# Moving the statistics and scales of later batches behind the first tile's maxima in a fused attention and expert kernel

## The chip, the cores and the metric

The kernel runs on one core of one Trainium2 chip. The metric is the device time of one execution in microseconds. Times inside an execution come from one profiled execution, counted from the start of its span.

## What is computed

The input x is 4 batches of 512 tokens with 128 features, float32. The reference, cut to what matters:

```python
def reference(x, ctx, mask, Wq, bq, Wk, bk, Wv, bv, Wo, bo, router_w, router_b, w1, w2):
    n = layernorm(x)                               # per token, over 128 features
    q, k, v = n @ Wq + bq, ctx @ Wk + bk, ctx @ Wv + bv   # 16 heads of 8, 77 keys per batch
    w = softmax(where(mask, -inf, q k^T / sqrt(8)))
    x = x + (w @ v) @ Wo + bo
    m = layernorm(x)
    probs = softmax(m @ router_w + router_b)       # 8 experts and one "identity" choice
    top_v, top_i = top_k(probs, 2)
    gates = sum(one_hot(top_i) * top_v)
    y = [gelu(m @ w1[e]) @ w2[e] for e in range(8)]
    return x + sum(gates[e] * y[e]) + gates[8] * m
```

## The kernel before

A tile is 128 tokens, so a batch is 4 tiles and there are 16 tiles. The program has three parts. The start loads inputs, normalises batch 0 and builds keys and values. The attention part runs over the 16 tiles and, behind them, routes finished batches and sends their rows to the experts' regions in memory (`slots`). The expert part runs over 39 blocks of rows, and a short end adds pairs of results and stores them.

Nothing schedules the work: each engine has its own program, written out by hand, and runs it in order. Semaphores join the engines. So an instruction that waits holds back all that stands behind it on its engine.

What one tile of the attention part is, engine by engine (n is the batch, t the tile in it, i the tile's number):

- PE `scores` (L791) multiplies queries and keys into four banks `ps_s`, in two halves.
- DVE `less_max` (L1084, L1088) takes each half's maxima `mx` and writes `sc`, the scores less their maxima: 4 instructions.
- ACT takes the exponential `ex` of `sc` (L673), one instruction.
- PE `attend` transposes `ex` in three pieces (L815) into the banks `ps_t`, ACT copies each piece to `exT` (`ex_t`, L560), and PE multiplies `exT` with the values `vbd` into `ps_av` (L824), 10 products.
- DVE `weigh` (L1105, L1106) divides by the sums and writes `av`. PE transposes `av` (`attn_t`, L799), ACT copies it to `avT`, PE projects it (L803). DVE `residual` adds the input (with `bo` added in advance, `xb_sb`).

These steps of different tiles overlap: in the program for tile i stand `scores` and `less_max` of tile i, `attend` and `weigh` of tile i-1, and `attn_t` and `residual` of tile i-2.

Each batch also needs its normalised input as the queries' source. That takes: DVE `stats1(b)` (L994, L997: 4 BN_STATS and 4 BN_AGGR, mean and variance of 4 tiles), ACT `seeds` (L570, L572: a first value for the scale), DVE `refine1` (L1002 to L1009: `veps`, `nt`, `nt`, `rstd`, `shift`, the last of which signals `shift1_ready`), ACT `store_xn` (L578: 4 instructions that write `xn_sb`), PE `fill_xn` (L753: 4 transposes), ACT's copy to `xnT`, and at tile 3 PE `fill_q` (L759) and ACT `store_q` for the next batch's queries.

Before the change DVE runs `stats1(1)` and `stats1(2)` right behind the values, ahead of the first tile's maxima, and `stats1(3)` in tile 2. `refine1` for batches 1 and 2 stands behind the first tile's maxima, ahead of `spread_v` (L1161, three instructions that put the expanded values into the layout `vbd`, the third from ACT's copy `vtail`). ACT makes the seeds of batches 1 and 2 ahead of its copy to `vtail`, and runs `store_xn(1)` in tile 0, behind that tile's `ex` and ahead of the copies `exT` of tile 0. In the first tile PE runs `expand_v` (L774) between two groups of `keep_warm` matmuls (L730), of 6 and of 8; these multiply a constant and their results are not used.

On POOL meanwhile run a MEMSET of `vbd`, two more MEMSETs, and `xb` (L460), four TENSOR_TENSOR of 128x512 that write `xb_sb`. DVE's instruction L1172, behind `spread_v`, completes `padrows`, which SP's queue waits for before it fills `slots` with padding.

## Time and profile before

| | us |
|---|---|
| median of 3 runs | 231.11 |
| lowest and highest of them | 230.93, 231.69 |
| the profiled execution's own time | 231.04 |
| its span | 229.1 |
| from the span's start to the first tile's maxima | 16.49 |
| to the maxima of tile 4 (first of batch 1) | 45.15 |
| to the first multiplication of the expert part | 134.36 |

The time of an execution is 1.9 us more than its span. In the rows below, a timeline row gives the start, the time from the start of the first to the end of the last instruction of a merged group, engine, line, operation, output and input. In brackets behind it is how long the engine had been idle and what ended the wait. Two instructions of an engine overlap by some 0.08 us, so intervals are taken from start to start.

### The profile page before, as it was taken

To read this page: it belongs to the slowest core of one execution; us is meant where nothing else is said; L and a number is where in the kernel's file an instruction comes from. 1 tells how busy PE (TensorE), PEld (TensorE's weight loads), DVE (VectorE), ACT (ScalarE), POOL (GpSimd) and SP (SyncE) were. 2 spreads that over 40 slices of the span, in tenths; PEclk is the share of its full clock that TensorE was granted. 3 is DMA by queue.
4 is the path that set the end of the run, shared out by engine and by line. 5 is a ranking of instruction groups with operands and counts; after the bars stand their busy time and mean duration, and the time that the engine had idled before them with its cause. 6 is when DMAs were issued, how large, how long until landed. Compare 5 with 4: busy or idle time off the path is not lost.

```text
span 229.1 us, 5292 instructions
## 1 busy us (share of the span) xinstructions
PE 190.9 (83%) x1499; PEld 162.4 (71%) x1500; DVE 154.7 (68%) x522; ACT 101.6 (44%) x211; POOL 102.3 (45%) x147
## 2 busy tenths in 40 slices
PE   7897598979998999999783597999999999999200
PEld 2454587858877887778772266889999999999200
DVE  3699849797889788988968755644555455454145
ACT  2522645757866786568674222223323323323000
POOL 7269201000206760576067762887445545555400
PEclk9999679999999999999997589999999999999855
DMA  3607699999920100010011231122222222210098
GB/s 102 186 0 310 225 322 353 294 375 379 373 74 32 43 10 3 19 50 13 1 33 43 75 82 48 48 60 70 66 76 54 69 64 69 58 49 4 3 292 257
DMA packets 23589, 26.83 MB, mean 117 GB/s; under 512 B 3591, under 2 KB 15936, under 8 KB 23567
## 3 DMA queue, kind: packets, MB, share of 16 engines
q1 hardware_dynamic: 20719, 22.70, 31.4%
q0 software_dynamic: 2272, 3.75, 5.2%
q8 instruction: 11, 0.18, 0.3%
q10 hardware_dynamic: 576, 0.11, 0.2%
q14 instruction: 11, 0.09, 0.1%
HBM read 10.54 MB, written 16.95 MB: 120 GB/s over the span
## 4 chain that ended last, share of the span: by engine, by line
PE 55%; DVE 26%; ACT 6%; DMA 5%; issue 4%; DVEq 1%; SPq 1%; POOL 1%; POOLq 0%
PE ps_s L948 14%; PE ps_av L824 11%; PE ps_av L957 7%; PE ps_o L957 7%; PE ps_t L815 5%; DVE sc L1088 5%; DVE mx L1084 4%; DMA pair_sb<-pairs 3%; PE ps_s L730 2%; ACT ex L673 2%; ACT xn_sb L578 2%; DMA ctx_sb<-in_ctx 2%; PE ps_t L939 2%; PE ps_s L791 2%; PE ps_t L759 1%
## 5 line engine op out<-in xcount | busy, mean ns | idle before, releaser
L528 POOL DMA_INDIRECT pairs<-yg,xg x39 | 38.3, 981 | 34.9 <-DVE yg L1273 27.1
L709 ACT ACTIVATE hT<-ps_s 128x512 f32<-128x512 f32 x39 | 23.3, 598 | 58.7 <-PE ps_s L948 55.4
L486 POOL DMA_INDIRECT slots<-rows,slot x32 | 31.6, 987 | 32.8 <-issue 32.8
L948 PE MATMUL ps_s<-xgT,w_now 128*128 128x128 f32 x312 | 42.0, 278 | 2.4 <-DVE xgT L1259 2.4
L824 PE MATMUL ps_av<-vbd,exT 128*128 128x99 f32 x320 | 40.9, 283 | 0.0
L824 PEld LDWEIGHTS ps_av<-vbd,exT 128*128 128x128 f32 x320 | 39.7, 201 | 1.4 <-issue 1.4
L948 PEld LDWEIGHTS ps_s<-xgT,w_now 128*128 128x128 f32 x312 | 37.9, 192 | 3.8 <-DVE xgT L1259 3.6
L1266 DVE COPY w_now<-w_sb 128x512 f32 x39 | 18.4, 472 | 19.8 <-issue 15.3
L815 PE MATMUL ps_t<-ident,ex 128*128 128x128 f32 x160 | 24.2, 283 | 4.5 <-ACT exT L560 3.7
L1084 DVE TENSOR_REDUCE mx<-ps_s 128x8 f32<-128x616 f32 x32 | 25.3, 790 | 2.9 <-PE ps_s L791 2.9
L1088 DVE TENSOR_TENSOR sc<-ps_s,mx 128x616 f32<-128x616 f32 x32 | 25.6, 800 | 1.1
L560 ACT COPY exT<-ps_t 128x384 f32<-128x384 f32 (+1 forms) x48 | 23.9, 514 | 3.1 <-PE ps_t L815 1.3
L673 ACT ACTIVATE ex<-sc 128x1232 f32<-128x1232 f32 x16 | 19.7, 1230 | 9.8 <-DVE sc L1088 9.7
L815 PEld LDWEIGHTS ps_t<-ident,ex 128*128 128x128 f32 x160 | 17.6, 142 | 6.9 <-ACT exT L560 4.0
L443 POOL TENSOR_TENSOR kbd<-kT,hm 128x308 f32<-128x308 f32 x4 | 2.8, 702 | 42.8 <-PE ps_s L791 37.6
L957 PE MATMUL ps_av<-w_sb,hT 128*128 x160 | 21.8, 279 | 0.0
L957 PE MATMUL ps_o<-w_sb,hT 128*128 x152 | 20.2, 276 | 0.0
L957 PEld LDWEIGHTS ps_av<-w_sb,hT 128*128 128x128 f32 x160 | 19.5, 191 | 0.2
L957 PEld LDWEIGHTS ps_o<-w_sb,hT 128*128 128x128 f32 x152 | 18.5, 192 | 0.0
L791 PE MATMUL ps_s<-kbd,qT 32*128 32x308 f32 x128 | 14.5, 469 | 0.3 <-issue 0.2
L1273 DVE TENSOR_SCALAR yg<-ps_av,xg 128x128 f32<-128x128 f32 x20 | 7.0, 350 | 10.0 <-PE ps_av L957 10.0
L730 PE MATMUL ps_s<-warm 128*128 128x512 bf16 x35 | 12.2, 510 | 1.5 <-DVE warm L1020 1.5
(173 smaller groups left out, 249.7 us busy)
## 6 DMA issues: line engine op xcount, KB each, us to landing
slots<-padrows SPq DMA_DIRECT2D x24, 260.0 KB, 5.4
slots<-padrows SPq DMA_DIRECT2D x8, 325.0 KB, 7.1
xg<-slots SPq DMA_DIRECT2D x39, 65.0 KB, 1.8
pairs<-zeros SPq DMA_DIRECT2D x4, 512.0 KB, 4.6
w_sb<-in_L_ffn_w SPq DMA_DIRECT2D x1, 2048.0 KB, 9.7
pair_sb<-pairs SPq DMA_DIRECT2D x3, 512.0 KB, 4.8
x_sb<-in_x SPq DMA_DIRECT2D x4, 256.0 KB, 6.5
out<-x_sb SPq DMA_DIRECT2D x3, 256.0 KB, 2.9
```

What stands on the lines that cost most here:

```text
L486: pool.indirect_dma_start(slots, bass.IndirectOffsetOnAxis(ap=slot[b][:, t, c:c + 1], axis=0), rows[:, t, :], None, bounds_check=ROWS - 1, ...
L528: pool.indirect_dma_start(pairs, bass.IndirectOffsetOnAxis(ap=xg[:, u, D + 1:D + 2].bitcast(U32), axis=0), yg[:, u % 4, :], None, bounds_c ...
L560: act.copy(dst, src).then_inc(t_used, 1)
L673: act.activation(ex[:, t % 2, 0:HK], sc[:, t % 2, :], ACT.Exp).then_inc(ex_ready, 1)
L709: act.activation(hT[:, u % 2, :], ps_h[u % 2], ACT.Gelu).then_inc(h_used, 1)
L791: m = pe.matmul(ps_s[:, g, 0:GK], qT[r, P * t:P * (t + 1)], kbd[r, :, :].rearrange("p h k -> p (h k)"), start=True, stop=True)
L815: m = pe.transpose(ps_t[bank][:, P * (c - a):P * (c - a + 1)], ex[:, par, P * c:P * (c + 1)], ident[:, :])
L824: m = pe.matmul(ps_av[:, (DH + 1) * head0[c]:(DH + 1) * head0[c] + VC], exT[:, par, P * c:P * (c + 1)], v, start=c == 0, stop=c == NCH - 1 ...
L948: m = pe.matmul(ps_h[par][:, P * c:P * (c + 1)], w1_now[:, par, P * c:P * (c + 1)], xgT[:, par, :], start=True, stop=True)
L957: m = pe.matmul(ps_y[par], hT[:, par, P * c:P * (c + 1)], w2_sb[:, bass.ds(e + P * c, D)], start=c == 0, stop=c == FC - 1)
L1084: link(dve.tensor_reduce(m, s, AX.X, ALU.max))
L1088: dve.tensor_tensor(o.rearrange("p (g h k) -> p g h k", g=2, k=NK), s, m.rearrange("p (g h) -> p g h", g=2).unsqueeze(3) .to_broadcast([P, ...
```

## The change

- DVE: `stats1(1)`, `stats1(2)` and `stats1(3)` now stand in tiles 1, 2 and 3, each behind the tile's maxima. `refine1` is done for batch 1 alone at the end of tile 1, and for batches 2 and 3 together in tile 3, where batch 3's stood.
- DVE: the first tile's maxima follow the values directly, and `spread_v` and L1172 follow the maxima.
- ACT: the seeds of batch 1 are made in tile 1 behind its `ex`, those of batches 2 and 3 in tile 3. `store_xn(1)` stands in tile 2, behind the copies `exT` of tile 1 and ahead of tile 2's `ex`. The copy to `xnT` moves from tile 2 to tile 3.
- PE: `fill_xn` for batch 1 stands one tile later. Of the 14 `keep_warm` matmuls of tile 0, 4 are left, behind `expand_v`.
- The table of bank numbers follows the order, so the pieces of tile 1 use the other one of the two `ps_t` banks.

```diff
@@ table of banks
-            if t == 1 and n < B - 1:
+            if t == (2 if n == 0 else 1) and n < B - 1:
                 add_fills(("xn", n + 1))
@@ ACT
-            act.wait_ge(stats1_ready, B - 1)
-            seeds(seed1[:, TT:NT - TT], mv1[:, TT:NT - TT, 1], 2, seed1_ready)
             copy_fill(PRE_V, vtail[:, :], ps_t[PRE_V % 2][:, 0:2 * VB])
@@
-                if t == 2 and kind != "last":
+                if t == (3 if kind == "first" else 2) and kind != "last":
                     number, bank = fill("xn", n + 1)
                     copy_fill(number, xnT[:, :], ps_t[bank][:, :])
@@
+                if t == 2 and kind == "first":
+                    act.wait_ge(shift1_ready, 2)
+                    store_xn(1)
                 act.wait_ge(s_used, i * 2 + 2)
                 act.activation(ex[:, t % 2, 0:HK], sc[:, t % 2, :], ACT.Exp).then_inc(ex_ready, 1)
@@
+                if t == 1 and kind == "first":
+                    act.wait_ge(stats1_ready, 2)
+                    seeds(seed1[:, TT:2 * TT], mv1[:, TT:2 * TT, 1], 2, seed1_ready)
                 if t == 3 and kind == "first":
                     act.wait_ge(stats1_ready, B)
-                    seeds(seed1[:, NT - TT:NT], mv1[:, NT - TT:NT, 1], 3, seed1_ready)
-                if t == 0 and kind != "last":
-                    act.wait_ge(shift1_ready, 2 if kind == "first" else 3)
+                    seeds(seed1[:, 2 * TT:NT], mv1[:, 2 * TT:NT, 1], 3, seed1_ready)
+                if t == 0 and kind == "mid":
+                    act.wait_ge(shift1_ready, 3)
                     store_xn(n + 1)
@@ PE
                 if t == 0 and kind == "first":
-                    keep_warm(ps_t[PRE_Q % 2][:, :], 6)
                     expand_v()
-                    keep_warm(ps_t[PRE_Q % 2][:, :], 8)
+                    keep_warm(ps_t[PRE_Q % 2][:, :], 4)
@@
-                if t == 1 and kind != "last":
+                if t == (2 if kind == "first" else 1) and kind != "last":
                     fill_xn(*fill("xn", n + 1), n + 2)
@@ DVE
-            for b in range(1, B - 1):
-                stats1(b)
@@
                 if t == 0 and kind == "first":
-                    refine1(slice(TT, NT - TT), 2)
                     spread_v()
@@
-                if t == 2 and kind == "first":
-                    stats1(B - 1)
+                if t >= 1 and kind == "first":
+                    stats1(t)
@@
+                if t == 1 and kind == "first":
+                    refine1(slice(TT, 2 * TT), 2)
@@
                 if t == 3 and kind == "first":
                     router_constants()
-                    refine1(slice(NT - TT, NT), 3)
+                    refine1(slice(2 * TT, NT), 3)
```

In the blocks of instructions below, line numbers of the changed kernel differ by a few: L1085 and L1089 there are L1084 and L1088 of the kernel before.

On DVE, from the last maxima's subtraction of tile 0 to the first maxima of tile 1, before:

```order
L1088 TENSOR_TENSOR sc<-ps_s,mx 128x616
L1002 TENSOR_SCALAR veps<-mv 128x8
L1004 TENSOR_TENSOR nt<-seed 128x8
L1005 SCALAR_TENSOR_TENSOR nt<-nt,veps 128x8
L1007 SCALAR_TENSOR_TENSOR rstd<-nt,seed 128x8
L1009 SCALAR_TENSOR_TENSOR shift<-mv,rstd 128x8
L1161 TENSOR_TENSOR vbd<-ps_av,headrow 128x4x4x27
L1161 TENSOR_TENSOR vbd<-ps_o,headrow 128x4x4x27
L1161 TENSOR_TENSOR vbd<-vtail,headrow 128x4x2x27
L1172 TENSOR_SCALAR padrows<-dest 128x5
L1084 TENSOR_REDUCE mx<-ps_s 128x8
```

The same place and what follows in the changed kernel, to the division of tile 0:

```order
L1089 TENSOR_TENSOR sc<-ps_s,mx 128x616
L1162 TENSOR_TENSOR vbd<-ps_av,headrow 128x4x4x27
L1162 TENSOR_TENSOR vbd<-ps_o,headrow 128x4x4x27
L1162 TENSOR_TENSOR vbd<-vtail,headrow 128x4x2x27
L1172 TENSOR_SCALAR padrows<-dest 128x5
L1085 TENSOR_REDUCE mx<-ps_s 128x8
L1089 TENSOR_TENSOR sc<-ps_s,mx 128x616
L1085 TENSOR_REDUCE mx<-ps_s 128x8
L1089 TENSOR_TENSOR sc<-ps_s,mx 128x616
L997 BN_STATS st<-x_sb 128x6 x4
L1000 BN_AGGR mv<-st 128x2 x4
L1106 RECIPROCAL rsum<-ps_av 128x16
```

The five instructions of `refine1` are gone from between `sc` and `vbd`, and one batch's statistics stand between tile 1's maxima and tile 0's division.

On ACT, from the queries of batch 0 to the copies of tile 0, before:

```order
L565 ACTIVATE qT<-ps_t,bqs_sb 128x512
L570 ACTIVATE seed<-mv,eps_sb 128x8
L572 ACTIVATE seed<-seed 128x8
L560 COPY vtail<-ps_t 128x216
L673 ACTIVATE ex<-sc 128x1232
L578 ACTIVATE xn_sb<-x_sb,shift,rstd 128x128 x4
L560 COPY exT<-ps_t 128x384
```

And in the changed kernel, to the seeds of batch 1:

```order
L565 ACTIVATE qT<-ps_t,bqs_sb 128x512
L560 COPY vtail<-ps_t 128x216
L674 ACTIVATE ex<-sc 128x1232
L560 COPY exT<-ps_t 128x384
L560 COPY exT<-ps_t 128x512
L560 COPY exT<-ps_t 128x384
L674 ACTIVATE ex<-sc 128x1232
L570 ACTIVATE seed<-mv,eps_sb 128x4
L572 ACTIVATE seed<-seed 128x4
```

The copies `exT` of tile 0 now follow its `ex` directly. `xn_sb` and its wait for `shift` have left tile 0.

On PE, around the first tile, before:

```order
L730 MATMUL ps_t<-warm 128x512 x8
L791 MATMUL ps_s<-kbd,qT 128x308 x4
L815 MATMUL ps_t<-ident,ex 128x128 x10
L824 MATMUL ps_av<-vbd,exT 128x99 x10
L753 MATMUL ps_t<-ident,xn_sb 128x128 x4
L791 MATMUL ps_s<-kbd,qT 128x308 x4
```

And in the changed kernel (its L734, L795, L819 and L828 are the lines above):

```order
L734 MATMUL ps_t<-warm 128x512 x4
L795 MATMUL ps_s<-kbd,qT 128x308 x4
L819 MATMUL ps_t<-ident,ex 128x128 x10
L828 MATMUL ps_av<-vbd,exT 128x99 x10
L795 MATMUL ps_s<-kbd,qT 128x308 x4
L803 MATMUL ps_o<-ident,av 128x128
```

The four transposes of `xn_sb` no longer stand between tile 0's products and tile 2's scores.

## Rows read from the trace of the kernel before

**Rows 1.** The page: granted TensorE clock in 40 slices, and shares of the chain.

```profile
PEclk9999679999999999999997589999999999999855
...
PE 55%; DVE 26%; ACT 6%; DMA 5%; issue 4%; DVEq 1%; SPq 1%; POOL 1%; POOLq 0%
```

**Rows 2.** The chain of waits, 16 to 27 us: start us, us, what.

```profile
23.66 1.65 ACT xn_sb L578 x4
```

**Rows 3.** Timeline of DVE, 13 to 25 us: start us, us, what, idle before.

```profile
16.49 0.77 DVE L1084 TENSOR_REDUCE mx<-ps_s 128x8 f32<-128x616 f32 x1
...
18.83 0.80 DVE L1088 TENSOR_TENSOR sc<-ps_s,mx 128x616 f32<-128x616 f32 x1
...
20.78 1.19 DVE L1004 TENSOR_TENSOR nt<-seed 128x8 f32<-128x8 f32 x1
...
23.55 0.59 DVE L1161 TENSOR_TENSOR vbd<-ps_av,headrow 128x432 f32<-128x432 f32 x1
...
24.58 0.37 DVE L1161 TENSOR_TENSOR vbd<-vtail,headrow 128x216 f32<-128x216 f32 x1
...
24.94 0.79 DVE L1084 TENSOR_REDUCE mx<-ps_s 128x8 f32<-128x616 f32 x1
```

**Rows 4.** Timeline of POOL, the same columns, 14 to 23 us.

```profile
14.27 2.52 POOL L450 MEMSET vbd<- 128x2880 f32 x1 [0.89 <-DVE v_sb L1057]
...
18.22 4.94 POOL L460 TENSOR_TENSOR xb_sb<-x_sb,bo_sb 128x512 f32<-128x512 f32 x4
```

**Rows 5.** Timeline of DVE, tiles 1 to 4 (28 to 46 us).

```profile
30.88 0.26 DVE L1105 RECIPROCAL rsum<-ps_av 128x16 f32<-128x16 f32 x1 [2.78 <-PE ps_av L824]
...
32.43 0.80 DVE L1084 TENSOR_REDUCE mx<-ps_s 128x8 f32<-128x616 f32 x1 [0.97 <-PE ps_s L791]
...
35.52 0.86 DVE L994 BATCH_NORM_STATS2 st<-x_sb 128x6 f32<-128x128 f32 x4
...
36.71 0.26 DVE L1096 TENSOR_TENSOR base_sb<-ps_o,xb_sb 128x128 f32<-128x128 f32 x1
...
37.43 0.23 DVE L1105 RECIPROCAL rsum<-ps_av 128x16 f32<-128x16 f32 x1
...
37.90 0.79 DVE L1084 TENSOR_REDUCE mx<-ps_s 128x8 f32<-128x616 f32 x1
...
42.91 0.26 DVE L1105 RECIPROCAL rsum<-ps_av 128x16 f32<-128x16 f32 x1 [1.11 <-PE ps_av L824]
...
44.27 0.17 DVE L1002 TENSOR_SCALAR veps<-mv 128x4 f32<-128x4 f32 x1
...
45.15 0.79 DVE L1084 TENSOR_REDUCE mx<-ps_s 128x8 f32<-128x616 f32 x1
```

**Rows 6.** Timeline of PE, 13 to 37 us.

```profile
13.86 0.80 PE L791 MATMUL ps_s<-kbd,qT 32*128 32x308 f32 x8 [0.18 <-issue]
...
15.90 1.04 PE L774 MATMUL ps_av<-v_sb,repeat 77*128 77x108 f32 x8
...
25.72 0.90 PE L815 MATMUL ps_t<-ident,ex 128*128 128x128 f32 x3 [3.73 <-ACT exT L560]
26.41 4.43 PE L824 MATMUL ps_av<-vbd,exT 128*128 128x99 f32 x20
...
31.59 0.80 PE L791 MATMUL ps_s<-kbd,qT 32*128 32x308 f32 x8
...
33.94 2.37 PE L824 MATMUL ps_av<-vbd,exT 128*128 128x99 f32 x20
```

**Rows 7.** Timeline of ACT, 19 to 44 us.

```profile
19.73 1.23 ACT L673 ACTIVATE ex<-sc 128x1232 f32<-128x1232 f32 x1 [1.07 <-DVE sc L1088]
```

**Rows 8.** Windows: stretch, length, busy us (instructions) by engine, clock, DMA.

```profile
24.00:25.00 1.00, 0.00 (x0) 0.00 (x0) 1.00 (x5) 1.00 (x4) 0.18 (x2) 0.84 0.10 37
36.00:38.00 2.00, 1.04 (x11) 0.46 (x10) 1.86 (x12) 0.87 (x1) 0.70 (x1) 1.00 1.01 343
```

**Rows 9.** Timeline of PE where the expert part begins.

```profile
128.49 5.28 PE L730 MATMUL ps_s<-warm 128*128 128x512 bf16 x12
```

More of the change, by code:

```diff
@@ L1012, in refine1 @@
             def refine1(tiles, count):
-                dve.wait_ge(stats1_ready, (1, B - 1, B)[count - 1])
+                dve.wait_ge(stats1_ready, (1, 2, B)[count - 1])
                 refine(mv1, veps1, seed1, nt1, rstd1, shift1, tiles, seed1_ready, count, shift1_ready)
```

## The prediction

> **What bounds the kernel now.** I read the page first. Its chain of waits lies on PE for 55% and on DVE for 26% of the span, with 5% on transfers and 4% on issue, so time won early in the attention part should reach the end [rows 1]. The clock row shows two dips inside the work: slices 5 and 6 (23 to 34 us), and slices 21 to 23, between attention and experts. The first lies where the change works.
>
> The chain between 16 and 27 us goes from DVE's `shift` over ACT's `xn_sb` at 23.66 [rows 2]. ACT has `store_xn(1)` queued ahead of tile 0's copies `exT`, and PE waits 3.73 us for such a copy, until 25.72 [rows 6]. So the first tile's attention waits for the normalisation of batch 1, which nothing needs until batch 1 begins. The timeline of DVE shows why that is so late: an `nt` of 128x8 takes 1.19 us there [rows 3], while its relative `veps` takes 0.17 us later [rows 5]. It stands beside POOL's four `xb` instructions, 4.94 us from 18.22, or 1.235 each [rows 4]. Three DVE instructions of `refine1` in a row last as long as one `xb` each. PE's idleness costs again: the clock, at 2.4 GHz before, falls in the window of 24 to 25 us (mean 0.84 of full) with PE idle since about 22 [rows 8], and the products of tile 0 take 4.43 us for what takes 2.37 in the next tile [rows 6]. DVE waits 2.78 us for them [rows 5].
>
> **The change part by part.** The maxima of DVE carry the sum, since in the changed order DVE is the engine that is waited for in tiles 0 to 3. I follow their starts, which are 16.49, 24.94, 32.43, 37.90 and 45.15 for tiles 0 to 4 now [rows 3, 5].
>
> Tile 0 starts earlier. Two batches of statistics go from ahead of it, 2 x 1.19 (one batch is 35.52 to 36.71 [rows 5]) = 2.38 us. That would put the maxima at 14.11, but the scores start at 13.86 [rows 6], and where DVE waits for scores the maxima start 0.84 after them (31.59 to 32.43 [rows 5, 6]). So they start at 14.70: gain 1.79.
>
> `refine1` goes from tile 0. A tile's maxima and subtractions take 3.09 (32.43 to 35.52 [rows 5]), so `refine1` fills 19.58 to 23.55 now [rows 3]: gain 3.97.
>
> `spread_v` and L1172 now fall beside `xb`. Today they take 1.39 (23.55 to 24.94 [rows 3]), with POOL done. Changed, they begin at 14.70 + 3.09 = 17.79. The first two read one operand in PSUM and one in SBUF; the subtraction `sc` at 18.83 is the same kind, ran beside `xb` and kept its 0.80 [rows 3, 4]. They end at 18.82 (1.03, from 23.55 to 24.58). The third reads `vtail` and `headrow`, both in SBUF, like `nt`, and the first `xb` holds it until 18.22 + 1.235 = 19.46. L1172 is a TENSOR_SCALAR from SBUF to SBUF; its nearest rows are `nt`, held, and the `veps` ahead of it, which ended at 20.75 just before `nt` started at 20.78 [rows 3]. I take it as held by the second `xb`, so tile 1's maxima start at 20.75. That is 2.96 in place of 1.39: loss 1.57. The bounds are 0.3 (neither held) and 4.0 (each held one `xb` longer than I take it).
>
> The Trainium skill (SBUF — State Buffer, section "Who interferes with whom") says that a VectorE instruction with two SBUF inputs contends with a GpSimd instruction that reads SBUF, and that TENSOR_SCALAR contends when it runs in a two-port mode. By that rule the maxima of tile 0 beside POOL's MEMSETs (from 14.27 [rows 4]) are free, and it speaks against this change, which moves two instructions under `xb`: the 1.57 above. By the rule's other half the first to start holds the pair, so the third `spread_v` could hold up the second `xb` and L1172 would wait 0.3 longer, for 225.3 in all. I keep 20.75.
>
> Tile 1 is where the second half of the gain lies. Now it takes 7.49 (24.94 to 32.43), two waits for PE in it. Changed, it is the maxima 3.09, `stats1(1)` 1.19, the division `weigh` 0.47 (37.43 to 37.90) and `refine1` 0.88 (44.27 to 45.15) [rows 5], in all 5.63, if nothing is late: gain 1.86. I looked at each:
> - Tile 0's `ex` starts 1.79 earlier, at 17.94, and ends at 19.17 [rows 7]. Before it ACT must copy `vtail`. From `expand_v` at 15.90 [rows 6] to the time when ACT idles for `sc` (19.73 - 1.07 [rows 7]) that took at most 2.76; it now starts at 14.6, behind the scores, since the 6 `keep_warm` are gone, so it is done by 17.4.
> - Without `store_xn` the copies follow, and tile 0's products end some 3.9 after `ex` (tile 1: 31.59 + 0.80 to 33.94 + 2.37 [rows 6]), at about 23.1. DVE asks for them at 20.75 + 3.09 + 1.19 = 25.03.
> - `refine1` needs ACT's seeds. These follow tile 1's `ex`, which starts at about 23.9 and lasts 1.23 [rows 7]; two small instructions later `nt` can go at 25.7, when DVE reaches it too. A tie.
>
> Tiles 2 and 3. Tile 2 holds one batch of statistics before and after, so it stays at 5.47 (32.43 to 37.90). ACT's `store_xn(1)`, 1.65 [rows 2], stands ahead of tile 2's `ex` now. It starts behind tile 1's copies, at about 27.9, and ends at 29.5, when `sc` of tile 2 is done too (26.4 + 3.1). The `ex` is needed at 31.9, so the cover is about 1 us. PE's `fill_xn` follows at 29.5 and delays tile 3's scores to 30.2, wanted by DVE from 31.8 on. Tile 3 gets a batch of statistics that it had not. DVE waits there 1.11 us for PE [rows 5], so its 1.19 costs nothing: maxima 3.09 + statistics 1.19 + residual 0.72 = 5.00 against PE's 5.01 (37.90 to 42.91). Tile 3 stays at 7.25, and one `refine1` for two batches is as many instructions as one for one.
>
> The removed `keep_warm` are 10 matmuls in tile 0. PE is then busy with `expand_v`, 4 of them and the scores until about 19. The longest holes I find are 1 us each, around 23.7 and 25. Where PE was busy 1.04 of 2 us (36 to 38 us) the clock stayed at 1.00 [rows 8]. So I take full clock, and the saved slow products are already in tile 1's 1.86. SP's padding starts 4 us earlier with L1172; POOL's queue keeps its order.
>
> Sum: 1.79 + 3.97 - 1.57 + 1.86 = **6.05 us**. Tile 4's maxima start at 39.1 in place of 45.15. The profiled execution took 231.04, 0.07 below the median, which changes nothing. 231.04 - 6.05 = **225.0**.
>
> **The rivals.**
> - L1172 is not held. Then tile 1's maxima start at 19.6, 1.2 earlier: **223.8**. Its columns are 5, and no row has this form beside `xb`. Chance 0.16.
> - The third `spread_v` and L1172 are each held one `xb` more: 1.24 later, **226.2**. Against it: three held instructions in a row took one `xb` each. Chance 0.10.
> - The clock falls once, near 25 us. PE's busy time from 23.1 to 25.5 is only the scores. Then tile 1's products take 2.06 more, the other PE work of that tile up to 1 more, and tile 3's maxima are some 2.7 late: **227.7**. Against it: before the fall at 24.7 PE had been idle for 2.7 us in one piece. Chance 0.13.
> - **Slower than before.** The same fall, but the clock stays at 1.2 GHz for tiles 1 to 3. Each tile then costs about 3 us (2.06 in the products, 1 in transposes, scores and projection), 9 in all: 225.0 + 9 = **234.0**. It is slower than before once more than two tiles run so. For it: only 4 `keep_warm` stand in the tile and DVE is the bound, so PE has a hole in each tile. Against it: the clock came back within 7 us of falling, with such work. Chance 0.04.
> - The clock in front of the experts comes back at another moment. 12 `keep_warm` fill 128.49 to 133.77 at 1.2 GHz [rows 9], with the return in slice 23. At half clock 3 us of work take the place of 1.5, so a return 3 us earlier or later gives or costs 1.5. **223.5 to 226.5**. Chance 0.06.
> - The gain is not passed on (a late `store_xn` or transfer eats over half of it): **228 to 231**. Chance 0.03.
>
> **How the numbers follow.** The forecast of 225.0 (224.5 to 225.5) has 0.48. A measurement of this kernel tells 0.3%, 0.7 us, from no change. Only the fourth case and a corner of the last are not faster by that: faster 0.95, same 0.01, slower 0.04. The range runs from 223.3, with L1172 not held and a little of the clock's earlier return, to 227.8, with the clock's fall; it leaves out the fourth case, the last, and edges, about 0.1 to 0.15.
>
> **What would show it.** In the changed profile: maxima of tile 0 at 14.7; the third `vbd` instruction held to 19.5 and L1172 to 20.7; no PE wait of more than 1.5 us before tile 1 is done; granted clock 1.00 from 20 to 40 us and products of tile 0 in 2.4; maxima of tiles 1, 2, 3, 4 at 20.8, 26.4, 31.9, 39.1; no wait for PE ahead of tile 2's division (the 1.11 gone); from tile 4 on the same intervals as now. It is wrong if the clock dips between 20 and 35 us, if DVE shows a wait for `seed` or for `av` in tiles 1 to 3, or if the experts begin less than 5 us earlier.

## The result and the profile after

| | before | changed |
|---|---|---|
| median of 4 runs, us | 231.4 | 225.44 |
| lowest and highest | 230.93, 231.89 | 224.73, 226.67 |
| the profiled execution's own time | 231.04 | 225.15 |
| its span | 229.1 | 223.1 |

The ratio is 0.9748, with a 95% interval of 0.9698 to 0.9798. The forecast was 225.0, and the profiled execution gained 5.89 us where 6.05 were forecast. Part of that agreement is luck, as the rows show.

The page of the changed kernel, its span, the granted clock in 40 slices and the shares of the chain, answers to [rows 1]:

```profile
span 223.1 us, 5270 instructions
...
PEclk9999999999999999999995699999999999999955
...
PE 53%; DVE 28%; ACT 7%; issue 5%; DMA 4%; DVEq 1%; POOL 1%; SPq 0%; POOLq 0%
```

The first dip, in slices 5 and 6, is gone. The second one, between attention and experts, is still there, in slices 25 and 26 (22 to 24 before). The chain lies a little less on PE and a little more on DVE.

The timeline of DVE in the changed kernel, tiles 0 to 4 (start, time, line, operation, output and input, idle before), answers to [rows 3] and [rows 5]:

```profile
14.08 0.86 DVE L1060 TENSOR_SCALAR v_sb<-v_sb,validT 77x128 f32<-77x128 f32 x4
15.40 0.80 DVE L1085 TENSOR_REDUCE mx<-ps_s 128x8 f32<-128x616 f32 x1 [0.46 <-PE ps_s L795]
...
18.49 0.60 DVE L1162 TENSOR_TENSOR vbd<-ps_av,headrow 128x432 f32<-128x432 f32 x1
...
19.52 0.94 DVE L1162 TENSOR_TENSOR vbd<-vtail,headrow 128x216 f32<-128x216 f32 x1
20.38 1.23 DVE L1172 TENSOR_SCALAR padrows<-dest 128x5 int32<-128x5 int32 x1
21.53 0.79 DVE L1085 TENSOR_REDUCE mx<-ps_s 128x8 f32<-128x616 f32 x1
...
26.98 0.16 DVE L1007 TENSOR_TENSOR nt<-seed 128x4 f32<-128x4 f32 x1 [0.55 <-ACT seed L572]
...
27.65 0.79 DVE L1085 TENSOR_REDUCE mx<-ps_s 128x8 f32<-128x616 f32 x1
...
33.10 0.79 DVE L1085 TENSOR_REDUCE mx<-ps_s 128x8 f32<-128x616 f32 x1
...
38.12 0.26 DVE L1106 RECIPROCAL rsum<-ps_av 128x16 f32<-128x16 f32 x1
...
40.37 0.79 DVE L1085 TENSOR_REDUCE mx<-ps_s 128x8 f32<-128x616 f32 x1
```

Two rows of the kernel before that these are compared with, the group of value instructions and the instruction of `padrows`:

```profile
13.35 0.86 DVE L1057 TENSOR_SCALAR v_sb<-v_sb,validT 77x128 f32<-77x128 f32 x4
...
24.87 0.16 DVE L1172 TENSOR_SCALAR padrows<-dest 128x5 int32<-128x5 int32 x1
```

The reader should see four things. The third `vbd` instruction takes 0.94 in place of 0.37, and the instruction of `padrows` 1.23 in place of 0.16: these are the two that the change put beside POOL's `xb`. The first one, whose first operand is in PSUM, takes 0.60, against 0.59. There is no wait for PE any more ahead of the divisions (38.12 has no bracket, where [rows 5] have 1.11). But `nt` at 26.98 waits 0.55 for ACT's seed.

The timeline of PE in the same stretch, answering to [rows 6], with the transposes and products of tile 0 and the wait for `av` in tile 3:

```profile
19.95 1.66 PE L819 MATMUL ps_t<-ident,ex 128*128 128x128 f32 x10 [0.54 <-ACT ex L674]
21.45 2.37 PE L828 MATMUL ps_av<-vbd,exT 128*128 128x99 f32 x20
...
33.24 0.33 PE L803 MATMUL ps_o<-ident,av 128*128 128x128 f32 x1 [1.51 <-DVE av L1107]
```

The transposes of tile 0 run in one piece, without the 3.73 us wait in the middle, and the products take 2.37 in place of 4.43.

**Where the 5.89 us came from.** The start of DVE's last group of value instructions (13.35 before, 14.08 after, L1057 and L1060) is a mark ahead of everything that the change touches. Counted from it, tile by tile:

| DVE, us | before | changed | difference | forecast |
|---|---|---|---|---|
| mark to tile 0's maxima | 3.14 | 1.32 | -1.82 | -1.79 |
| tile 0 | 8.45 | 6.13 | -2.32 | -2.40 |
| tile 1 | 7.49 | 6.12 | -1.37 | -1.86 |
| tile 2 | 5.47 | 5.45 | -0.02 | 0 |
| tile 3 | 7.25 | 7.27 | +0.02 | 0 |
| sum, mark to tile 4's maxima | 31.80 | 26.29 | -5.51 | -6.05 |

The row of tile 1 needs a warning: the 7.49 of the kernel before holds the stretch at half clock, and in another profile with the same instructions up to there it was 6.37. Against that one tile 1 gains 0.25 and the sum is 4.45.

The mark itself came 0.73 later, so tile 4 starts 4.78 earlier (45.15 to 40.37). The rest was won at the second dip of the clock. The windows over it in the kernel before (stretch, length, busy us and instructions of PE, its weight loads, DVE, ACT and POOL, granted clock, DMA share, GB/s):

```profile
124.00:132.00 8.00, 4.70 (x14) 2.08 (x15) 6.16 (x43) 2.55 (x7) 6.17 (x7) 0.50 0.23 64
132.00:134.00 2.00, 2.00 (x7) 0.77 (x5) 0.43 (x1) 0.00 (x0) 1.39 (x3) 0.52 0.40 83
```

The same windows over the dip in the changed kernel:

```profile
116.00:124.00 8.00, 1.61 (x10) 1.09 (x12) 6.75 (x51) 2.58 (x12) 5.95 (x7) 0.51 0.14 46
126.00:128.00 2.00, 1.99 (x10) 0.83 (x7) 0.89 (x5) 0.00 (x0) 1.39 (x3) 0.91 0.37 91
```

The `keep_warm` matmuls and the first multiplication there, in the changed kernel (the first answers to [rows 9]):

```profile
124.11 3.66 PE L734 MATMUL ps_s<-warm 128*128 128x512 bf16 x11 [0.24 <-issue]
...
128.26 1.16 PE L951 MATMUL ps_s<-xgT,w_now 128*128 128x128 f32 x8 [0.27 <-DVE xgT L1261]
```

In both, the clock is at 1.2 GHz for about 10 us. But the `keep_warm` matmuls ahead of the experts start at 128.49 and 124.11, and the clock was back only at the end of the first group and in the middle of the second. So the first multiplication of the experts moved from 134.36 to 128.26, by 6.10, 1.3 more than tile 4. Some 0.2 of it was lost again up to the end.

### The profile page after: what moved, and what is told of

Read it like the earlier page. It is cut to its first block, busy times and chain, and to the rows that moved or that the text cites. A ratio compares the mean times of both kernels' runs of the same rounds, so it can differ in the third digit from the quotient of the medians.

```text
span 223.1 us, 5270 instructions
## 1 busy us (share of the span) xinstructions
PE 186.2 (83%) x1487; PEld 159.2 (71%) x1490; DVE 153.0 (69%) x522; ACT 101.5 (45%) x211; POOL 102.6 (46%) x147
## 3 DMA queue, kind: packets, MB, share of 16 engines
q0 software_dynamic: 2272, 3.75, 5.4%
## 4 chain that ended last, share of the span: by engine, by line
PE 53%; DVE 28%; ACT 7%; issue 5%; DMA 4%; DVEq 1%; POOL 1%; SPq 0%; POOLq 0%
PE ps_s L951 15%; PE ps_av L828 8%; PE ps_av L960 7%; PE ps_o L960 7%; DVE sc L1089 6%; DVE mx L1085 6%; PE ps_t L819 4%; PE ps_s L734 3%; ACT ex L674 3%; DMA pair_sb<-pairs 3%; ACT xn_sb L578 2%; PE ps_t L942 2%; PE ps_s L795 2%; PE ps_t L763 1%; PE ps_o L807 1%
## 5 line engine op out<-in xcount | busy, mean ns | idle before, releaser
L828 PE MATMUL ps_av<-vbd,exT 128*128 128x99 f32 x320 | 38.8, 274 | 0.0
L828 PEld LDWEIGHTS ps_av<-vbd,exT 128*128 128x128 f32 x320 | 37.6, 192 | 1.4 <-issue 1.4
L1085 DVE TENSOR_REDUCE mx<-ps_s 128x8 f32<-128x616 f32 x32 | 25.3, 790 | 2.4 <-PE ps_s L795 2.4
L1089 DVE TENSOR_TENSOR sc<-ps_s,mx 128x616 f32<-128x616 f32 x32 | 25.6, 799 | 1.1
L819 PE MATMUL ps_t<-ident,ex 128*128 128x128 f32 x160 | 23.9, 280 | 1.2 <-ACT ex L674 1.1
L819 PEld LDWEIGHTS ps_t<-ident,ex 128*128 128x128 f32 x160 | 17.3, 141 | 3.6 <-ACT ex L674 1.7
L795 PE MATMUL ps_s<-kbd,qT 32*128 32x308 f32 x128 | 15.3, 469 | 0.5 <-DVE sc L1089 0.2
L734 PE MATMUL ps_s<-warm 128*128 128x512 bf16 x34 | 11.8, 508 | 1.8 <-DVE warm L1023 1.5
```

What stands on the lines that cost most here:

```text
L795: m = pe.matmul(ps_s[:, g, 0:GK], qT[r, P * t:P * (t + 1)], kbd[r, :, :].rearrange("p h k -> p (h k)"), start=True, stop=True)
L819: m = pe.transpose(ps_t[bank][:, P * (c - a):P * (c - a + 1)], ex[:, par, P * c:P * (c + 1)], ident[:, :])
L828: m = pe.matmul(ps_av[:, (DH + 1) * head0[c]:(DH + 1) * head0[c] + VC], exT[:, par, P * c:P * (c + 1)], v, start=c == 0, stop=c == NCH - 1 ...
L1085: link(dve.tensor_reduce(m, s, AX.X, ALU.max))
L1089: dve.tensor_tensor(o.rearrange("p (g h k) -> p g h k", g=2, k=NK), s, m.rearrange("p (g h) -> p g h", g=2).unsqueeze(3) .to_broadcast([P, ...
```

## The experiments

Each kernel was run 4 to 10 times, beside the kernel before. Since the mark moves between executions (13.35 to 14.59), I give from each profile the time from the mark to the maxima of tile 4. In the changed kernel it repeats closely: 26.29 and, run again, 26.30. In the kernel before it does not: it was 31.80 in the first profile and 30.74 in the one with the warm tail, which differs only in instructions far behind tile 4. So a gain counted from 31.80 may hold up to 1.1 us of chance. The next column goes from the maxima of tile 4 to the first multiplication of the experts.

| kernel | mark to tile 4 | tile 4 to experts | median us | before beside it | ratio, interval |
|---|---|---|---|---|---|
| before | 31.80 | 89.21 | 231.4 | | |
| changed | 26.29 | 87.89 | 225.44 | 231.4 | 0.9748, 0.9698 to 0.9798 |
| changed, again | 26.30 | 88.11 | 225.66 | 231.0 | 0.9793, 0.9727 to 0.9859 |
| changed, `xb` late | 24.75 | 87.93 | 222.92 | 231.0 | 0.9678, 0.9605 to 0.9752 |
| before, `xb` late | 26.23 | 88.19 | 225.14 | 231.0 | 0.9759, 0.9696 to 0.9823 |
| changed, `xb` in halves | 25.21 | 87.98 | 224.55 | 231.0 | 0.9739, 0.9677 to 0.9802 |
| changed, 14 `keep_warm` | 26.29 | 88.09 | 225.0 | 231.06 | 0.9740, 0.9702 to 0.9779 |
| changed, 0 `keep_warm` | 26.30 | 89.20 | 225.88 | 231.06 | 0.9767, 0.9727 to 0.9806 |
| changed, warm tail | 26.31 | 87.85 | 224.87 | 231.06 | 0.9730, 0.9700 to 0.9760 |
| changed, `xb` late, warm tail | 24.68 | 87.79 | 223.05 | 231.06 | 0.9642, 0.9612 to 0.9673 |
| before, ACT's part alone | 28.03 | 89.70 | 229.03 | 231.17 | 0.9920, 0.9881 to 0.9959 |
| before, DVE's part alone | 32.31 | 89.22 | 231.77 | 231.14 | 1.0051, 1.0019 to 1.0082 |
| changed, statistics ahead | 25.86 | 87.89 | 224.49 | 231.17 | 0.9730, 0.9663 to 0.9797 |
| before, warm tail | 30.74 | 87.78 | 229.72 | 231.17 | 0.9951, 0.9908 to 0.9994 |

The column from tile 4 to the experts shows something that no experiment was made for. Leave out the three kernels with a warm tail. In the three profiles in which the clock had fallen during tiles 0 to 3 (before, DVE's part alone, 0 `keep_warm`), the `keep_warm` matmuls ahead of the experts took 4.90 to 5.28 and the experts began 89.2 behind tile 4. In the eight others those matmuls took 3.66 to 4.02, and in seven of them the experts began 87.9 to 88.2 behind tile 4 (in ACT's part alone the clock fell in tile 5). So the 1.3 us went with the first dip, which the change removed, and may not be chance. With one profile of each kernel that is a pattern and not a cause shown.

My theory: POOL's `xb` instructions hold DVE's instructions that take two operands, or a TENSOR_SCALAR, from SBUF; in the kernel before this falls on `refine1`, and behind it ACT's copies and PE's products of the first tile wait and the clock falls. Its rivals: DVE is slowed by the transfers that run at the time, the order alone is what counts, or the clock or the `keep_warm` matmuls are.

### The changed kernel again

> The changed kernel once more, beside its variants. Expected: the maxima of tile 1 some 6.1 us behind those of tile 0 (15.40 to 21.53 in its first profile), tile 2 and later 4.8 to 5.5 us earlier than in the kernel before, and 225 to 226 us. What the first profile leaves open: its scores started 0.72 us later than in the kernel before, and its half-clock stretch in front of the experts was shorter. If both are chance, they differ again here; if they belong to the change, they repeat.

The interval from the maxima of tile 0 to those of tile 1 was 6.13, as in the first profile. The mark stood at 14.15. It is not a matter of the change: in the kernels made from the one before, with the same instructions up to there, it stood at 13.35 in the first profile and between 14.13 and 14.18 in four others. So the 0.73 that the changed kernel seemed to lose at the start is the kernel before starting early that time; in the other profiles of the changed kernel and its variants the mark stood between 13.39 and 14.59. The shorter stretch in front of the experts did repeat: `keep_warm` took 3.93 for 11 records, and the experts began 88.11 behind tile 4. By the expectation, that speaks for its belonging to the change.

### POOL's xb behind L1172

```diff
             pool.wait_ge(ld_small, 16 * 4)
+            pool.wait_ge(pads_ready, 2)
             for b in range(B):
                 xb(b)
```

In the changed kernel:

> The changed kernel with POOL's four xb instructions behind padrows (they wait for DVE's L1172). Theory, the third spread_v and L1172 are held by xb: they then take 0.37 and 0.16 again, tile 1's maxima come 1.65 us earlier (4.5 us behind tile 0's in place of 6.1), tile 0's products are just in time, and the total is about 1.6 us shorter than the changed kernel. Rival, they are slow because the transfers of the pairs' zeros run then (DMA share 1.0): they stay at 0.94 and 1.23 and the time stays. L1172 itself no longer waits for anything else, so the padding in memory starts earlier too.

The timeline of DVE and of POOL in this kernel:

```profile
18.84 0.37 DVE L1163 TENSOR_TENSOR vbd<-vtail,headrow 128x216 f32<-128x216 f32 x1
19.12 0.16 DVE L1173 TENSOR_SCALAR padrows<-dest 128x5 int32<-128x5 int32 x1
19.20 0.79 DVE L1086 TENSOR_REDUCE mx<-ps_s 128x8 f32<-128x616 f32 x1
```

```profile
19.43 4.96 POOL L460 TENSOR_TENSOR xb_sb<-x_sb,bo_sb 128x512 f32<-128x512 f32 x4 [1.13 <-issue]
```

The two instructions take 0.37 and 0.16 again, and tile 0 takes 4.48 in place of 6.13: 1.65 less, the number expected. The transfers ran all the same (DMA share 1.00 from 18.8 to 19.3 us, while the two instructions ran), so they are not the cause. The `xb` instructions now run beside tile 1, where nearly all of DVE's instructions keep their times; only `veps` is held, 0.48 at 23.94.

In the kernel before, with the same line:

> The kernel before with the same single edit: POOL's xb behind L1172. Theory, refine1 is held by xb: its five instructions take 0.9 us in place of 4.0, tile 1's maxima start at about 21.9 in place of 24.94, tile 0's products run at full clock from about 23.3, tile 2's maxima come about 5 us earlier (27.2 in place of 32.43), and the total is about 5 us shorter: 226 us, nearly what the whole change gives. Rival, the order of the work is what counts and the holding costs only its 3.1 us or less: 228 us or more.

```profile
20.38 0.16 DVE L1003 TENSOR_SCALAR veps<-mv 128x8 f32<-128x8 f32 x1
20.57 0.17 DVE L1005 TENSOR_TENSOR nt<-seed 128x8 f32<-128x8 f32 x1
...
22.66 0.79 DVE L1085 TENSOR_REDUCE mx<-ps_s 128x8 f32<-128x616 f32 x1
...
26.53 0.26 DVE L1106 RECIPROCAL rsum<-ps_av 128x16 f32<-128x16 f32 x1 [0.71 <-PE ps_av L825]
```

```profile
23.73 0.55 PE L816 MATMUL ps_t<-ident,ex 128*128 128x128 f32 x3 [0.92 <-ACT exT L561]
24.12 2.37 PE L825 MATMUL ps_av<-vbd,exT 128*128 128x99 f32 x20
```

`refine1`'s instructions take 0.16 and 0.17 in place of 1.2, with a DMA share of 1.03 from 20 to 22 us. PE waits 0.92 for the copy in place of 3.73, the clock does not fall, the products take 2.37. One line on POOL, with the old order everywhere else, gives 5.57 us to tile 4 and a median of 225.14, as much as the whole change (5.51 and 225.44). So what the change won is mostly what the held instructions had cost, with the waits of ACT and PE and the half clock that hung on them.

### The xb instructions in halves

```diff
-                pool.tensor_tensor(o, v, bo_sb[...].to_broadcast([P, TT, D]),
-                                   ALU.add).then_inc(xb_ready, 1)
+                for h in range(2):
+                    i = pool.tensor_tensor(o[:, 2 * h:2 * h + 2], v[:, 2 * h:2 * h + 2],
+                                           bo_sb[...].to_broadcast([P, 2, D]), ALU.add)
+                i.then_inc(xb_ready, 1)
```

> The changed kernel with each xb as two instructions of 256 columns (eight of about 0.62 us in all). Theory, a held DVE instruction waits for the end of the one POOL instruction that runs: the third spread_v and L1172 together last about 1.2 us less at most and 0.6 on average, tile 1's maxima start 0.6 to 1.2 us earlier, total 0.6 to 1.2 us shorter. Rival, POOL's stream as a whole is what slows DVE: they last as long as before (0.94 and 1.23) and the time stays.

```profile
19.43 0.39 DVE L1164 TENSOR_TENSOR vbd<-vtail,headrow 128x216 f32<-128x216 f32 x1
19.75 0.70 DVE L1174 TENSOR_SCALAR padrows<-dest 128x5 int32<-128x5 int32 x1
20.36 0.78 DVE L1087 TENSOR_REDUCE mx<-ps_s 128x8 f32<-128x616 f32 x1
```

```profile
18.85 5.67 POOL L461 TENSOR_TENSOR xb_sb<-x_sb,bo_sb 128x256 f32<-128x256 f32 x8
```

L1172's counterpart is held for 0.70 in place of 1.23, about one instruction of the now eight (5.67 in all, 0.71 each). By that count the second of them ends at about 20.27, and the held one ends at 20.45, its own 0.16 behind. So a held instruction lasts to the end of the POOL instruction that runs, not of POOL's stream. Tile 4 comes 1.08 earlier.

### The keep_warm matmuls of tile 0

```diff
-                    expand_v()
-                    keep_warm(ps_t[PRE_Q % 2][:, :], 4)
+                    keep_warm(ps_t[PRE_Q % 2][:, :], 6)
+                    expand_v()
+                    keep_warm(ps_t[PRE_Q % 2][:, :], 8)
```

> The changed kernel with the 14 keep_warm matmuls of tile 0 back (6 ahead of expand_v, 8 behind it). Theory, their removal is neither gain nor loss: expand_v ends 1.4 us later, so vtail and tile 0's ex and products come about 1 us later, but DVE asks for these products 2 us after they are ready (23.8 against 25.8 in the changed kernel), so tile 2's maxima stay where they are, 12.3 us behind those of tile 0, and the time is the same within 0.3 us. Rival, the removal was part of the gain: about 1 us longer.

Tile 4 stood at 26.29 from the mark, the same to 0.01. Without any of them (only `expand_v()` left):

> The changed kernel with none of the keep_warm matmuls of tile 0. Theory: the clock is held by the real work, granted 1.00 from 16 to 40 us, and the time is the same within 0.3 us. Rival: with PE idle between expand_v and tile 1's scores and again behind ex, the clock falls between 18 and 26 us, the products of tile 0 or 1 take 4.4 in place of 2.37, and the time is 1 to 3 us longer.

A window of that kernel, and PE's products of tile 0:

```profile
20.00:24.00 4.00, 4.00 (x24) 3.88 (x23) 3.93 (x6) 1.54 (x3) 4.00 (x6) 0.59 1.02 404
```

```profile
21.77 3.10 PE L828 MATMUL ps_av<-vbd,exT 128*128 128x99 f32 x20
```

Both expectations hold a part. The clock did fall, as the rival said: 0.59 from 20 to 24 us, and the products took 3.10. Up to tile 4 it cost nothing, 26.30 from the mark, since the products end at 24.87 and DVE asks for them at 25.50. But the whole execution was not free of it: the experts began 89.20 behind tile 4, 1.1 later than with 14 `keep_warm`, and the median is 225.88 against 225.0. The intervals of the two kernels overlap, so whether the 4 `keep_warm` that the change left are worth something there stays open.

### Warm matmuls between attention and experts

```diff
             logits(TAIL)
+            keep_warm(ps_s[:, 3, :], 6)
             ranks(TAIL)
+            keep_warm(ps_s[:, 3, :], 3)
             fill_x2n(NR - 1)
             logits(NR - 1)
+            keep_warm(ps_s[:, 3, :], 9)
             ranks(NR - 1)
```

> The changed kernel with keep_warm matmuls where PE waits between attention and experts: 6 ahead of the ranks of tiles 12 to 14, 3 behind them, 9 ahead of the ranks of tile 15. Theory, about 1 us of each run's time is the half clock there, and its moment of return is what makes runs differ by 1.9 us: the clock stays at 1.00 from 116 to 130 us, the 12 keep_warm ahead of the experts take 2.6 in place of 3.7 to 5.3, the first multiplication comes 0.3 to 1.6 earlier, the median falls by 0.3 to 1 us and the spread of the runs halves. Rival, PE reaches the real work of that stretch later, since it runs the added matmuls in order: the time grows by up to 1 us.

```profile
123.69 2.75 PE L734 MATMUL ps_s<-warm 128*128 128x512 bf16 x12
127.19 0.30 PE L945 MATMUL ps_t<-ident,xg 128*128 128x128 f32 x1 [0.75 <-DMA xg<-slots]
...
128.20 1.13 PE L954 MATMUL ps_s<-xgT,w_now 128*128 128x128 f32 x8
```

The clock stayed at 1.00 from 116 to 130 us and the last 12 `keep_warm` took 2.75. Yet the first multiplication came at 128.20, against 128.26 in the changed kernel: PE now waits there for the rows `xg` (0.75 at 127.19). The six runs span 224.66 to 225.41, 0.75 us, where the eight of the changed kernel span 224.73 to 227.25, 2.5 us. The median fell by 0.6 to 0.8. That the clock has to do with the spread shows in those eight runs: the four with a mean clock of 0.951 to 0.953 took 224.73 to 225.63, the four with 0.926 to 0.940 took 225.70 to 227.25. That it is this dip's return is not shown. Without a warm tail, four runs with 14 `keep_warm` lay within 0.6 us and so did four with the statistics ahead, while with it the changed kernel with `xb` late spread by 1.7 and the kernel before by 3.3. The same in the kernel before:

> The kernel before with the same keep_warm matmuls between attention and experts. Theory: the changed kernel's first profile won 1.3 us in this stretch only because its clock came back earlier; it is not part of the change. With these matmuls the clock stays at 1.00 in the kernel before too, its keep_warm ahead of the experts take 2.7 in place of 5.3, and it gains 0.5 to 1.6 us: about 230. If it gains nothing, the stretch had no such cost, and the 1.3 us came from the change.

Its last 12 took 2.75 too, and the median fell from 231.17 to 229.72, by 1.45. By the medians this stretch cost the kernel before more than the changed one, which fits the 1.3 us. It does not show, as I had expected to read from it, that they are no part of the change. Its spread did not shrink (227.71 to 231.05). In this profile the first dip differed as well: tile 4 stood at 30.74 from the mark, 1.06 less than in the first profile of the kernel before, and all of it in tile 1 (6.37 in place of 7.49). The clock fell at about 26.7 and was back at about 30.1, 12.5 and 16.0 behind the mark, in place of 11.3 and 18.2, and the products for which DVE waits took 3.75 in place of 4.43. So the kernel before has a second place where the clock's moment counts.

In the profile of the changed kernel with the warm tail the clock fell once near the place where I had put a rival:

```profile
26.00:30.00 4.00, 3.62 (x21) 3.62 (x22) 3.25 (x10) 3.04 (x9) 0.00 (x0) 0.65 0.94 344
```

```profile
28.45 3.42 PE L828 MATMUL ps_av<-vbd,exT 128*128 128x99 f32 x20
...
33.23 0.33 PE L803 MATMUL ps_o<-ident,av 128*128 128x128 f32 x1 [0.19 <-DVE av L1110]
```

The products of tile 1 took 3.42, and PE waited 0.19 for `av` ahead of 33.23, in place of 1.51 ahead of 33.24. They ended at 31.87, and DVE divides at 32.62. Tile 3 started at the same distance from the mark (19.04 against 19.02). The fall cost nothing up to tile 4.

### Both

> The changed kernel with both edits, POOL's xb behind L1172 and the keep_warm matmuls between attention and experts. If both causes are right and apart from each other their gains add: about 222.4 us, and a narrow spread. If the second costs more than it gives, more than the 222.9 of the first alone.

The median of 223.05 is not below the 222.92 of `xb` late alone. The fastest run of all (222.19) is among these, and the spread is 1.7. The intervals overlap, so whether the second edit adds anything to the first stays open. In this profile the clock fell in spite of the warm tail (0.77, 0.50 and 0.87 in the three windows of 2 us from 118 us), and 9 of the added matmuls took 3.68 in place of 2.11. The version with `xb` late alone, one line on top of the changed kernel, is the simplest of the fastest.

### Parts of the change alone

ACT's part, in the kernel before. `store_xn(1)` goes to tile 1 here; in the change it goes to tile 2, since its scales come later there:

```diff
+                if t == 1 and kind == "first":
+                    act.wait_ge(shift1_ready, 2)
+                    store_xn(1)
                 act.wait_ge(s_used, i * 2 + 2)
@@
-                if t == 0 and kind != "last":
-                    act.wait_ge(shift1_ready, 2 if kind == "first" else 3)
+                if t == 0 and kind == "mid":
+                    act.wait_ge(shift1_ready, 3)
                     store_xn(n + 1)
```

> The kernel before with one part of the change, and only on ACT: store_xn(1) stands in tile 1, behind the copies exT of tile 0 and ahead of tile 1's ex. DVE's order stays. Theory, DVE's held refine1 is the cause, not ACT's queue: the copies come 3.5 us earlier (about 21.6 in place of 25.2), but tile 0's products still wait for vbd until 25.0 (in place of 26.4), so 1.4 us is gained, or up to 3.4 if the clock no longer falls; total 227.7 to 229.7. Rival, ACT's queue is what held tile 0: products start at about 22.5 and the time comes to 226 or less.

```profile
21.78 1.66 PE L818 MATMUL ps_t<-ident,ex 128*128 128x128 f32 x10 [0.26 <-ACT ex L676]
25.78 2.47 PE L827 MATMUL ps_av<-vbd,exT 128*128 128x99 f32 x20 [2.33 <-DVE vbd L1164]
```

Tile 0's transposes run through, and the products then wait 2.33 for DVE's `vbd`, behind the held `refine1`. The clock did not fall in this wait (the window of 24 to 26 us is at 1.00, with PE busy 0.22 us of 2), and the products took 2.47. It gives 3.77 to tile 4 and 2.1 us in the median, a part of the change's gain, and the time that the theory had (227.7 to 229.7). Behind tile 4 some of it was lost again in this profile:

```profile
49.55 3.44 PE L827 MATMUL ps_av<-vbd,exT 128*128 128x99 f32 x20
```

```profile
53.03 0.26 DVE L1108 RECIPROCAL rsum<-ps_av 128x16 f32<-128x16 f32 x1 [2.67 <-PE ps_av L827]
```

The clock fell in tile 5 (0.59 and 0.55 from 48 to 52 us), and that tile took 7.94 in place of 6.41. So there DVE does wait for the slow products.

The order of DVE's part in tile 0, `refine1` behind `spread_v` and L1172. The change takes `refine1` on to tile 1; here it stays in tile 0, since ACT's `store_xn(1)` waits for it there:

```diff
                 if t == 0 and kind == "first":
-                    refine1(slice(TT, NT - TT), 2)
                     spread_v()
                     dve.tensor_scalar(padrows[...]).then_inc(pads_ready, 1)
+                    refine1(slice(TT, NT - TT), 2)
```

> The kernel before with the other half of the change alone: on DVE spread_v and L1172 stand ahead of refine1 in tile 0; ACT's store_xn(1) stays in tile 0, ahead of the copies exT. Theory: the xb instructions then hold the third spread_v, L1172 and veps in place of three of refine1's, shift comes no earlier (about 0.5 us later), and with it xn_sb, the copies and tile 0's products; the time is that of the kernel before or up to 0.7 us longer. Rival: DVE's order alone brings the gain, 2 us or more.

```profile
21.36 0.38 DVE L1161 TENSOR_TENSOR vbd<-vtail,headrow 128x216 f32<-128x216 f32 x1
21.67 1.23 DVE L1171 TENSOR_SCALAR padrows<-dest 128x5 int32<-128x5 int32 x1
...
23.00 1.11 DVE L1004 TENSOR_TENSOR nt<-seed 128x8 f32<-128x8 f32 x1
...
24.55 0.20 DVE L1009 SCALAR_TENSOR_TENSOR shift<-mv,rstd 128x8 f32<-128x8 f32 x1
...
32.00 0.26 DVE L1105 RECIPROCAL rsum<-ps_av 128x16 f32<-128x16 f32 x1 [4.17 <-PE ps_av L824]
```

`xb` now holds L1172's counterpart and one `nt`, and `shift` still comes at 24.55. ACT's copies wait for it as before. DVE then stands 4.17 us for tile 0's products. It is 0.51 later at tile 4 and 0.5% slower. So neither of these moves alone does what the change does: ACT's needs DVE's to give `vbd` early, and DVE's new order without ACT's only moves the wait.

### The statistics' place

```diff
             i.then_inc(v_ready, 1)
+            for b in range(1, B - 1):
+                stats1(b)
@@
-                if t >= 1 and kind == "first":
+                if t == 3 and kind == "first":
                     stats1(t)
```

> The changed kernel with stats1(1) and stats1(2) back ahead of the first tile's maxima; the scales stay where the change put them. Theory: the maxima of tile 0 come 1.8 us later, beside later xb instructions, the third spread_v and L1172 are held again, tile 1 has 1.19 us less on DVE; tile 2 starts 0.7 to 1.5 us later, tile 2 loses its statistics but then waits for PE, so tile 4 starts 0.3 to 1 us later than in the changed kernel. Rival, the statistics' place gives the gain: 2 us or more longer.

```profile
16.93 0.77 DVE L1087 TENSOR_REDUCE mx<-ps_s 128x8 f32<-128x616 f32 x1
...
21.02 0.39 DVE L1164 TENSOR_TENSOR vbd<-vtail,headrow 128x216 f32<-128x216 f32 x1
21.33 1.23 DVE L1174 TENSOR_SCALAR padrows<-dest 128x5 int32<-128x5 int32 x1
...
27.43 0.16 DVE L1007 TENSOR_TENSOR nt<-seed 128x4 f32<-128x4 f32 x1 [1.23 <-ACT seed L572]
```

This went against my expectation. Tile 4 comes 0.43 earlier than in the changed kernel, not later, and the median is 224.49. The maxima of tile 0 start 1.8 later. But the third `vbd` instruction, at 21.02, meets a POOL instruction near its end and takes 0.39, so only L1172's counterpart is held and tile 0 takes 5.55 in place of 6.13. Tiles 1 and 2 have no statistics and take 5.62 and 4.29 in place of 6.12 and 5.45; tile 1 wins less than a batch of statistics, since DVE now waits 1.23 for the seed. The hold that this order happened to miss is worth 0.58, more than the 0.43, so without the miss tile 4 would come about 0.15 later than in the changed kernel (an estimate from these rows). So moving the statistics, a part of the change, brought little or no gain; the gain lies in the rest, the place of the scales on DVE and ACT.

## Why the prediction was right, and where not

- **What bounds the kernel.** Right. POOL's `xb` held `refine1`, and ACT's queue passed the delay on. Taking only the holding away gave 5.57 us to tile 4 (4.5 from the other profile of the kernel before). The Trainium skill (SBUF — State Buffer, "Who interferes with whom") says that a VectorE instruction with two SBUF inputs contends with a GpSimd instruction that reads SBUF, and that a TENSOR_SCALAR can contend in a two-port mode. These runs agree: the one with two SBUF operands and the TENSOR_SCALAR were held (0.94, 1.23), the one with an operand in PSUM was not (0.60). In which mode the TENSOR_SCALAR ran, no trace shows.
- **Tile 0.** Right: 1.82 and 2.32 against 1.79 and 2.40. The third `spread_v` and L1172 were held by one `xb` each, as I chose between the bounds; the two rivals at 223.8 and 226.2 did not come. The 0.3 us by which L1172 might have waited longer came as 0.08 at most (6.13 against 6.05).
- **Statistics.** The term of 1.79 was measured as such, but to count it as a gain was a mistake of view: the same work came back in tiles 1 and 3. With the statistics left where they were, the kernel was no slower. The sum was not hurt, since tile 1 was charged its 1.19 and tile 3 had a wait to hide the other.
- **Tile 1.** Mis-sized by 0.49. The step that failed is "two small instructions later `nt` can go at 25.7, when DVE reaches it too. A tie." The seed came when I had it, 4.9 us behind tile 1's maxima, at 26.45. But `nt` started 0.53 behind the seed's end, where in the kernel before and in the one with the statistics ahead it follows 0.11 behind (7.63 to 7.74, 27.32 to 27.43). In eight profiles of the changed kernel and its variants it is 0.52 or 0.53. What takes the other 0.4 us stays open; the term was the wait for `seed`, put at 0 and measured at 0.55. The prediction had named a wait for `seed` as a sign that it is wrong, and here it was. The gain of 1.37 is also not firm: the 7.49 that it is counted from was 6.37 in another profile.
- **Tiles 2 and 3.** Right: 5.45 and 7.27. The 1.11 us wait took in the statistics, and `store_xn(1)` ahead of `ex` cost nothing.
- **keep_warm.** Right up to tile 4, where 0, 4 or 14 of them give the same time. In the profiles of the changed kernel and its variants the clock stayed full in tile 0 with 4 or 14, but not in the one with 0, where the experts began 1.1 later.
- **The clock rival.** Wrong in its price. I put 2.7 us on a fall near 25 us. One came at about 27 us in one profile and cost 0, since DVE divides at 32.62 and PE has the products at 31.87 even at half clock. I had counted transposes and scores behind them as if DVE waited for each; tile 3's scores were wanted only at 33.1. The rival that the half clock lasts for three tiles was not seen.
- **In front of the experts.** The case that I gave 0.06 happened in the first profile, on the good side: 1.3 us. I had treated it as chance. It came again in the profiles in which the first dip was gone, so it may be a second payment for that dip, which the sum did not have; which of the two stays open. Together with an early start of the kernel before (0.73) it hid the 0.5 us that tile 1 fell short. So the sum met 225.0 with one term short by 0.5 and two that it did not hold, -0.73 and +1.3, which is luck. (The slices that the prediction calls 21 to 23 are 22 to 24 when the first is counted as 1.)
- **The noise.** I took 0.7 us as what a measurement can tell. The runs of the kernel before later went from 229.07 to 232.19, so one execution says less than I assumed.

## What to carry to other kernels

When a small instruction of one engine takes exactly as long as a large one of another, look for what they share before moving work: here one wait on POOL did as much as a reordering of three engines, and both together gave the shortest times (222.92 against 225.14 and 225.66). An instruction that waits in an in-order queue is paid for by all that stands behind it, so a move has to be made on every engine that passes the delay on; a part of it gave less than half of the gain or made the kernel slower. And compare profiles from a mark behind the start: in the changed kernel the time from it to tile 4 repeated to 0.01 us, while whole executions differed by 2.5. But where the clock falls inside the interval it does not repeat (31.80 and 30.74 in the kernel before), so one profile of each kernel is not enough there.

## What the runs showed of the hardware

- A DVE TENSOR_SCALAR of 128x5 with operands in SBUF lasted 1.23 us beside a POOL TENSOR_TENSOR of 128x512, 0.70 beside one of 128x256, and 0.16 alone.
- Such a hold can be missed: started near the end of a POOL instruction, the third `vbd` instruction took 0.39, and the one behind it was held instead.
- The same instructions up to that point kept the clock at 1.00 in one execution and saw it fall between 26 and 30 us in another, with holes of up to 0.9 us on PE in both. In the kernel with ACT's part alone PE waited 2.33 us in one piece and the clock stayed. In the kernel before it fell in a wait of 3.73. So the length of the hole alone did not decide.
